# Overlapping the borders between four chained layers: quarters of the residual sum, the sigmoid and the gate product, and four expert units opened ahead of the routing weights

**Profile.** How to read it: one execution, slowest core, us unless ns; L and a number is a source line. 1 busy time by engine, 2 the same in 40 slices (tenths; PEclk the granted TensorE clock), 3 DMA queues, 4 the chain that set the end, 5 groups by cost and what they waited for, 6 DMA issues and landing times. The chain is left out here.

```text
span 1578.4 us, 23531 instructions
## 1 busy us (share of the span) xinstructions
PE 1452.6 (92%) x8504; PEld 820.1 (52%) x8504; DVE 1155.7 (73%) x2597; ACT 781.6 (50%) x1631; POOL 379.6 (24%) x339
## 2 busy tenths in 40 slices
PE   0687999999999999999999999987899999798998
PEld 0353755765665665575575575664344444344333
DVE  8879889798798888888898888754778878413112
ACT  4357567576676677667667667651221111111111
POOL 4030240150140140141131122151233333001222
PEclk9889999999999999999999999898999999898999
DMA  3000010010010000000000000002111110100111
GB/s 99 0 14 27 16 47 1 16 47 1 16 32 16 16 20 27 16 20 28 15 21 27 15 21 1 16 4 93 33 49 46 36 46 30 67 0 29 37 33 40
DMA packets 17825, 44.11 MB, mean 28 GB/s; under 512 B 3874, under 2 KB 9146, under 8 KB 16698
## 3 DMA queue, kind: packets, MB, share of 16 engines
q1 hardware_dynamic: 17722, 42.74, 8.2%
HBM read 40.63 MB, written 2.10 MB: 27 GB/s over the span
## 5 line engine op out<-in xcount | busy, mean ns | idle before, releaser
L1040 DVE SCALAR_TENSOR_TENSOR conv<-bank,taps,conv 128x510 f32<-128x510 f32 (+2 forms) x384 | 283.9, 743 | 34.9 <-ACT conv L797 25.2
L475 PE MATMUL bank<-rT,wf 128*128 128x512 f32 x512 | 259.0, 622 | 44.7 <-DVE rT L240 44.6
L1549 ACT ACTIVATE ffn_relu<-bank 128x512 f32<-128x512 f32 x100 | 59.7, 597 | 297.9 <-PE bank L1688 297.9
L1707 PE MATMUL bank<-ffn_weighted,ffn_chunk 128*128 128x512 f32 x400 | 190.7, 600 | 1.8 <-DVE ffn_weighted L1666 1.8
L1688 PE MATMUL bank<-rT,ffn_chunk 128*128 128x512 f32 x400 | 191.7, 604 | 0.0
L1666 DVE TENSOR_TENSOR ffn_weighted<-ffn_relu,bank 128x512 f32<-128x512 f32 x96 | 65.8, 687 | 145.5 <-POOL ffn_relu L1520 134.3
L1520 POOL TENSOR_TENSOR ffn_relu<-ffn_relu 128x512 f32<-128x512 f32 x96 | 107.5, 1119 | 247.3 <-ACT ffn_relu L1549 247.3
L475 PEld LDWEIGHTS bank<-rT,wf 128*128 128x128 f32 x512 | 91.7, 195 | 126.9 <-issue 121.1
L1270 POOL TENSOR_TENSOR sq<-sq,qsq 128x512 f32<-128x512 f32 x64 | 82.8, 1295 | 278.4 <-ACT sq L976 277.4
L1688 PEld LDWEIGHTS bank<-rT,ffn_chunk 128*128 128x128 f32 x400 | 77.3, 194 | 96.6 <-issue 96.5
L512 PE MATMUL bank<-zs,wo 128*128 128x512 f32 x256 | 120.8, 603 | 0.0
(11 more groups left out here) (273 smaller groups left out, 2758.3 us busy)
## 6 DMA issues: line engine op xcount, KB each, us to landing
ffn_chunk<-in_L_chunks_dram SPq DMA_DIRECT2D x25, 512.0 KB
wf<-in_wf_dram SPq DMA_DIRECT2D x8, 1024.0 KB, 4.9
wz<-in_wz_dram SPq DMA_DIRECT2D x8, 512.0 KB, 3.2
wo<-in_wo_dram SPq DMA_DIRECT2D x8, 512.0 KB, 3.3
ffn_spread<-in_L_spread_dram SPq DMA_DIRECT2D x33, 40.0 KB
m<-in_fT_dram SPq DMA_DIRECT2D x2, 512.0 KB, 5.0
xT<-in_xT_dram SPq DMA_DIRECT2D x1, 1024.0 KB, 8.7
slice<-in_fT_dram SPq DMA_DIRECT2D x8, 128.0 KB, 3.0
```

The costliest lines, as they stand in the source:

```text
L475: ins = pe.matmul(banks[bank_of(p, n)][:], wf[:, c, n // NH, :], rT[:, c, halves(n % NH)], start=(c == 0), stop=(c == CT - 1))
L1040: dve.scalar_tensor_tensor(acc[:, :, k:], src[:, :, 0:T - k], taps[:, n // NH, KS - 1 - k:KS - k], acc[:, :, k:], ALU.mult, ALU.add).then_inc(
L1707: last = pe.matmul(banks[4 + 2 * c + h][:], chunk[:, slot, CT + t, c * P:(c + 1) * P], hw[:, u, :], start=start, stop=stop, skip_group_che ...
```

**Old kernel.**

| what | value |
|---|---|
| time, median of 3 runs | 1584.22 us (1582.24 to 1587.15) |
| the profiled execution's own time | 1580.26 us |
| its span | 1578.4 us |
| TensorE matmul busy | 1452.6 us (92% of the span) |
| VectorE busy | 1155.7 us (73%) |
| ScalarE busy | 781.6 us (50%) |
| GpSimd busy | 379.6 us (24%) |
| mean granted TensorE clock | 0.974 |
| part one ends (its last sum of x) | about 1074 us |
| part two ends | about 1353 us |
| part three ends | about 1432 us |
| part four ends | about 1574 us, then the store |

**Task.**

```python
# every layer: x = x + layer(gate(x, side))
def gate(r, k, v, w, u, time_emb):            # k = v = the side input
    tf = sigmoid(sum(time_emb, -1)); decay = exp(-exp(w)) * (0.5 + 0.5 * tf)
    ek = exp(min(k, 30)); ekv = ek * v
    nf, df = scan(a = a * decay + ekv, b = b * decay + ek); nb, db = the same, reverse
    euk = exp(min(u + k, 30))
    num = nf + nb - ekv + euk * v; den = df + db - ek + euk
    return sigmoid(r) * (num / max(den, 1e-8)) * (0.8 + 0.2 * tf)

# layer one ends: out = norm(core) * silu(z); return out @ w_out
# layer two
scores = sigmoid(x @ gate_w.T); scores_b = scores + gate_bias
masked = where(in the best 4 of 8 groups, scores_b, -inf); top_idx = top_k(masked, 6)
topw = scores[top_idx] / (sum + 1e-20) * 2.5; w_dense = topw spread over 64 experts
h = relu(x @ w1)**2 * w_dense
out = h @ w2 + relu(x @ shared_up.T)**2 @ shared_down.T
# layer three
x, z = split(hidden @ W_in.T); x = x @ conv_w.T
out = ((x * D) * silu(z)) @ W_out.T
# layer four
top_vals, top_idx = top_k(x @ w_router, 2); w = softmax(top_vals) spread over 8 experts
out = sum over experts of (relu(x @ w_fc)**2 @ w_proj) * w
```

**Change tried.** The barrier between parts is split. An engine counts up when it has done its part (`arrive`) and waits for the others later (`depart`); between the two it already does the opening of the next part. VectorE adds the last results to `xT` in quarters (128 features by 512 tokens), ScalarE takes the sigmoid of each quarter as it is summed, and VectorE multiplies it with the gate (`border`). The last matmuls of part one and part three are ordered so that the quarters of the first half of the tokens come first, and the mixer goes through its units half by half. Buffers that the next part needs at once are put where the part before no longer reads them, and the weights of parts two, three and four are loaded ahead of the barrier or beside it (the mixer's weights during part two, by ScalarE's queue). TensorE makes the logits of the first half, one hidden unit, the logits of the second half, and another unit; it opens four units of weighted experts instead of two before it needs the weights. ScalarE's exponential for the gates of slice k+1 is placed behind unit 10 of its loop, that of slice 0 ahead of the loop. The output is stored in four quarters.

```diff
+
+    def features_read(sp):
+        sp.wait_ge(gram_full, NG * GK * B)
+        sp.wait_ge(qsq_ready, NG * 4)
+
+    def values_read(sp):
+        sp.wait_ge(z_ready, NG * NU)
         sp.wait_ge(gate_out, 16 * NG)
 
...
-        for u, b in enumerate((4, 5, 6, 7)):
+        for u in (0, 2, 1, 3):
             if u < 2:
                 pe.wait_ge(og_ready, NG * NU - 1 + u)
             else:
                 pe.wait_ge(ln_done, NG * NU - 3 + u)
             for v in range(GV):
-                output(NG - 1, u, b, v)
+                output(NG - 1, u, 4 + u, v)
 
...
         normalize(NG - 1, 7)
-        for u, b in enumerate((4, 5, 6, 7)):
-            add_output(NG - 1, u, b)
+
+    def last_sum(dve, k):
+
+        dve.wait_ge(out_full, (NG - 1) * 4 + k + 1)
+        return banks[4 + k // CT + NH * (k % CT)][:]
...
+def border(env, number, name, gate, sig, opened):
+
+
+    xT, rT, x_added = env["xT"], env["rT"], env["x_added"]
+    sig_ready, r_ready = env["sem"](name + "sig_ready"), env["sem"](name + "r_ready")
+
+    def place(k):
+        return k % CT, halves(k // CT)
+
+    def scalar(act):
+        for k in range(NH * CT):
+            c, h = place(k)
+            act.wait_ge(x_added, number * NH * CT + k + 1)
+            act.activation(sig[:, c, h], xT[:, c, h], ACT.Sigmoid).then_inc(sig_ready, 1)
+
+    def vector(dve, last_sum):
+        for h in range(NH):
+            for k in range(h * CT, h * CT + CT):
+                add_quarter(dve, env, k, last_sum)
+            for k in range(h * CT, h * CT + CT):
+                c, of = place(k)
+                opened(dve, k)
+                dve.wait_ge(sig_ready, k + 1)
+                dve.tensor_tensor(rT[:, c, of], sig[:, c, of], gate[:, c, of], ALU.mult).then_inc(r_ready, 1)
+
+    return dict(scalar=scalar, vector=vector, r_ready=r_ready)
+
+
+def add_quarter(dve, env, k, last_sum):
+    xT = env["xT"]
+    c, of = k % CT, halves(k // CT)
+    bank = last_sum(dve, k)
+    dve.tensor_tensor(xT[:, c, of], xT[:, c, of], bank, ALU.add).then_inc(env["x_added"], 1)
 
...
+    sig = side[:, 0:CT * NT].rearrange("p (c n) -> p c n", c=CT)
+    gate = side[:, CT * NT:].rearrange("p (c n) -> p c n", c=CT) if which == 0 else env["gates"][:, 1, :, :]
     NC = (NM + NS) // 2
-    LOGITS = 3
...
+    def gate_loaded(dve, k):
+        if which == 0 and k == 0:
+            dve.wait_ge(gate_in, 16)
+
+    start = border(env, 2 * which, name, gate, sig, gate_loaded)
+    r_ready = start["r_ready"]
+
+    def load(sp, c, slot, low=False):
+        sp.dma_start(chunk[:, slot, :, :],
+                     a[pre + "chunks"][ds(c, 1), :, :, :].rearrange("o p k n -> (o p) k n")).then_inc(chunk_in[slot], 16)
+        rows = a[pre + "spread"][ds(c, 1), :, :].rearrange("o e n -> (o e) n")
+        if not KB:
+            sp.dma_start(spread[:, slot, :], rows).then_inc(chunk_in[slot], 16)
+        else:
+            of, n = (rows[EA:E, :], E - EA) if low else (rows[0:EA, :], EA)
+            for i in range(3):
+                sp.dma_start(spread[i * n:(i + 1) * n, slot, :], of).then_inc(chunk_in[slot], 16)
+
+    def open_sync(sp):
+        if which == 0:
+            prior["features_read"](sp)
+        sp.dma_start(rw, a[pre + "router"].rearrange("(c p) e -> p c e", p=P)).then_inc(small_in, 16)
+        if which == 0:
+            sp.dma_start(bias, a["gate_bias"].partition_broadcast(P)).then_inc(small_in, 16)
+        load(sp, 0, 0)
+        load(sp, 1, 1)
+        if which == 0:
+            prior["values_read"](sp)
+            sp.dma_start(gate, env["gate_dram"]).then_inc(gate_in, 16)
+
     def sync(sp):
...
-    def scalar(act):
+    def scalar(act, ahead_of=None):
         def unit(n, slot):
             act.wait_ge(hidden_full, n + 1)
             act.activation(hr[:, slot, :], banks[slot % 2][:], ACT.Relu).then_inc(relu_done, 1)
 
-        for h in range(NH):
-            act.activation(sig[:, :, halves(h)], xT[:, :, halves(h)], ACT.Sigmoid).then_inc(sig_ready, 1)
+        for u in range(1 if which == 0 else 2):
+            unit(u, u)
         act.wait_ge(logits_full, 1)
         src = banks[LOGITS][:, 0:TT * E].rearrange("p (t e) -> p t e", t=TT)
         if which == 0:
             act.activation(sc[:], src, ACT.Sigmoid).then_inc(scores_ready, 1)
-            for u in range(UNWEIGHTED):
+            for u in range(1, UNWEIGHTED):
                 unit(u, u)
         else:
             act.wait_ge(sub_ready, 1)
-            act.activation(sc[:], sb_[:], ACT.Exp).then_inc(exp_ready, 1)
+            act.activation(sc[:], sb_[:], ACT.Exp).then_inc(scores_ready, 1)
         if KB:
 
-            for u in range(2):
+            for u in range(4):
                 unit(UNWEIGHTED + u, u)
             act.wait_ge(wT_full, 1)
             act.activation(wTb[:, 0:HALF], banks[0][0:KB, :], ACT.Copy)
@@ -1569,28 +1634,23 @@
 
         if late:
             late["scalar"](act)
-        before = 2 if KB else 0
+            ahead_of(act)
+        before = 4 if KB else 2
 
         def eight(k, n):
             for u in range(before, n):
                 unit(UNWEIGHTED + k * 8 + u, u % 4)
-                if late and u == 2:
-                    late["exp"](act, k)
-
+                if late and u == 10:
+                    late["exp"](act, k + 1)
+
+        if late:
+            late["exp"](act, 0)
         with act.Fori(0, NC // 2 - 1) as k:
             eight(k, 8 + before)
         eight(NC // 2 - 1, 8)
 
     def vector(dve):
         step = Chain(dve, dve_step)
-        for h in range(NH):
-            if which == 0:
-                dve.wait_ge(gate_in[h], 16)
-            dve.wait_ge(sig_ready, h + 1)
-            dve.tensor_tensor(rT[:, :, halves(h)], sig[:, :, halves(h)], gate[:, :, halves(h)],
-                              ALU.mult).then_inc(r_ready, 1)
-        if late:
-            late["total"](dve)
         dve.wait_ge(small_in, 16 * (2 - which))
         if which == 0:
...
             step(last)
+            late["total"](dve)
...
-        dve.wait_ge(acc_full, 1)
+
+    def last_sum(dve, k):
+
+        dve.wait_ge(acc_full, k // CT + 1)
+        return banks[4 + 2 * (k % CT) + k // CT][:]
+
+    def first_layer(pe, n, u, slot):
+
+        if not (isinstance(n, int) and n < 2):
+            pe.wait_ge(relu_done, n - 1)
+        t, h = u // 2, u % 2
         for c in range(CT):
-            for h in range(NH):
-                dve.tensor_tensor(xT[:, c, halves(h)], xT[:, c, halves(h)], banks[4 + 2 * c + h][:], ALU.add)
+            last = pe.matmul(banks[h][:], chunk[:, slot, c, t * P:(t + 1) * P], rT[:, c, halves(h)],
+                             start=(c == 0), stop=(c == CT - 1))
+        last.then_inc(hidden_full, 1)
+
+    def open_tensor(pe):
+        pe.wait_ge(small_in, 16 * (2 - which))
+        pe.wait_ge(chunk_in[0], ARRIVED)
+        for h in range(NH):
+            pe.wait_ge(r_ready, CT * (h + 1))
+            for tt in range(h * TT // NH, (h + 1) * TT // NH):
+                for c in range(CT):
+                    last = pe.matmul(banks[LOGITS][:, tt * E:(tt + 1) * E], rT[:, c, tt * P:(tt + 1) * P], rw[:, c, :],
+                                     start=(c == 0), stop=(c == CT - 1))
+            if h == NH - 1:
+                last.then_inc(logits_full, 1)
+            first_layer(pe, h, h, 0)
 
     def tensor(pe):
         def hidden(n, u, slot):
-
-            if not (isinstance(n, int) and n < 2):
-                pe.wait_ge(relu_done, n - 1)
-            t, h = u // 2, u % 2
-            for c in range(CT):
-                last = pe.matmul(banks[h][:], chunk[:, slot, c, t * P:(t + 1) * P], rT[:, c, halves(h)],
-                                 start=(c == 0), stop=(c == CT - 1))
-            last.then_inc(hidden_full, 1)
+            first_layer(pe, n, u, slot)
 
...
-            if u == 3:
-                last.then_inc(acc_full if stop else chunk_done, 1)
+            if stop:
+                last.then_inc(acc_full, 1)
+            elif u == 3:
+                last.then_inc(chunk_done, 1)
...
-        pe.wait_ge(small_in, 16 * (2 - which))
-        for tt in range(TT):
-            pe.wait_ge(r_ready, tt // (TT // NH) + 1)
-            for c in range(CT):
-                last = pe.matmul(banks[LOGITS][:, tt * E:(tt + 1) * E], rT[:, c, tt * P:(tt + 1) * P], rw[:, c, :],
-                                 start=(c == 0), stop=(c == CT - 1))
-        last.then_inc(logits_full, 1)
-
-        pe.wait_ge(chunk_in[0], ARRIVED)
-        for u in range(UNWEIGHTED):
-            hidden(u, u, 0)
-            if u >= 2:
+        if UNWEIGHTED:
+            for u in range(2, UNWEIGHTED):
+                hidden(u, u, 0)
                 second(u - 2, u - 2, 0, start=True)
-        if UNWEIGHTED:
             pe.wait_ge(chunk_in[1], ARRIVED)
-        for u in range(2):
+            for u in range(2):
+                hidden(UNWEIGHTED + u, u, FIRST)
+                second(u + 2, u + 2, 0)
+        for u in range(2, 4):
```

(204 more changed lines are left out.)

24 lines of the change are left out of this document (11 added, 13 removed).

**Estimate beforehand.** TensorE was taken to bound the kernel where the change acts, losing time at part hand-overs; 11.6, 9.5, 6.8 and 3 us made about 31, taken as 29 for possibly partial clock recovery, giving 1555 us, range 1547 to 1565.

**After the run.** The kernel now needs 1.6% less time.

The changed kernel takes 1558.91 us (median of 4 runs, 1557.71 to 1559.74), the kernel before 1583.23 us now that one more run has been added to its three. The ratio is 0.9841 with a 95% interval of 0.9822 to 0.9860: 24 us less. The profiled execution has a span of 1555.9 us (1578.4 before), a mean granted clock of 0.979 (0.974 before), and TensorE's matmuls are busy for 1448.4 us (1452.6).

A forecast was written before the change was run, and what follows sets the result against it.

The forecast's parts named there:

- Border one: Part one to two: 8.6 us gap, 3.4 slow clock, 3.69 us wait filled, 3.8 given back; 11.6 us gained.
- The step about the opened units: Border one: two more opened units (3.4 us) fill TensorE's 3.69 us wait before the transposes of the weights.
- Border two: Part two to the mixer: 6.4 us of gap, leaving 1.3 us, and 3.1 us of clock; 9.5 us gained.
- Border three: Mixer to part four: 3.3 us gap, 3 to 5 us clock, less a wait for the routing chain; 6.8 us.
- The end: Behind the last matmul: half of VectorE's 2.48 us of sums hidden, about as much of the store; 3 us.
- The way to the other side: Expert loop, first feed-forward part: TensorE waits some 1.1 us in each of 32 pairs, 35 us, ending at about 1590 us.

**Why the prediction was right on the time and wrong on where the clock comes back.**

The forecast was 1555 us in a range of 1547 to 1565, 29 us less than before. Measured were 1558.91 us, 24 us less.

**The main cause.** The gain is TensorE's idle time at the borders between the four layers, and the half clock that followed this idle time. Before, TensorE waited 8.65, 7.69 and 3.32 us at the three borders, and its next stretches ran at a granted clock of 0.50, 0.50 and 0.54. After, it waits 0.26, 1.71 and 0.26 us, at 1.00 behind each. Both halves of the change are needed for that. With the split barrier and the quarters but all loads behind the barrier the kernel took 1585.01 us, no gain at all: the waits came back as 8.95, 5.08 and 4.28 us, ended by DMAs or by a gate product that itself had waited for its load. With the early loads but a whole barrier it took 1578.27 us: now VectorE's and ScalarE's quarters stood behind TensorE's last matmul, with waits of 4.31, 3.65 and 4.25 us. The two losses, 26 and 19 us, add up to more than the 24 us of gain: the loads and the work on x run beside each other, so taking back either brings waits back at all three borders, and half clock behind them. What the quarters are worth alone, against sums of whole halves, was not tried.

**Border one, forecast 11.6 us, measured 8.7.** The gap closed (8.4 us), and the router matmuls and the units behind them ran at full clock: the first sixteen router matmuls took 1.97 us and the second sixteen 1.89, where all thirty-two had taken 7.06. The step about the opened units failed. The forecast let two more of them fill TensorE's 3.69 us wait for the routing weights (3.4 us) and gave back 3.8 us as waits, so that the waits grow by 0.4 us. The wait in front of the weights' transposes is still 3.31 us. Behind it come 1.38 us for the transposed weights, as before (1.39), and 3.43 us for the first weighted unit, where before a hidden unit and a wait of 1.71 us stood. That is 8.1 us of waits against 6.8, so they grew by 1.3. Behind them, 6.3 us ran at a clock of 0.61, where the kernel before had full clock; the forecast had no such term.

**Border two, forecast 9.5 us, measured 10.1 with the mixer's inner order.** This step was right: the wait went from 7.69 to 1.71 us (6.0), and the 64 matmuls of the mixer's first product from 30.77 to 27.70 us (3.1), at clock 1.00. The rest is mostly a wait of 0.94 us in front of the mixer's output product that is gone, which the forecast didn't count.

**Border three, forecast 6.8 us, measured 1.2.** This is the term that was mis-sized most. The gap closed by 3.1 us and the first hidden units ran at full clock, as said. It was given back behind them. Before, the hidden units at half clock lasted until the routing weights were ready, so TensorE did not wait for them and had its full clock again just then. After, TensorE did its four opened units by 1423.7 us and then waited 2.58 us and 1.37 us; the stretch behind ran at 0.56 for 8.6 us. The slow clock was not removed there but moved by one step. Besides, VectorE's chain from the logits to the weights grew from 6.4 us (1440.01 to 1446.40) to 8.0 us (1418.31 to 1426.29). Half of that shows in ScalarE's timeline of the changed kernel:

```profile
1420.31 0.60 ACT L1614 ACTIVATE ffn_relu<-bank 128x512 f32<-128x512 f32 x1 [2.85 <-PE bank L1749]
...
1420.92 1.28 ACT L1626 ACT_TABLE_LOAD   x1
1422.22 0.26 ACT L1626 ACTIVATE ffn_scores<-ffn_biased 128x64 f32<-128x64 f32 x1
```

The exponential's input was there at 1419.97 us, but ScalarE first took the relu of the second unit and then loaded its table, so the exponential ended 2.51 us behind its input; in the kernel before it was 1.64 us (1441.50 to 1443.14). Most of the other half is one step of VectorE, the product of the weights with the reciprocal of their sum, which took 0.82 us beside one of GpSimd's squares and 0.23 us before, where GpSimd was idle. Both are read from the traces and were not tried alone. The Trainium skill, page "ScalarE: Activation LUTs", section "What ACT_TABLE_LOAD costs", has about 1.28 us for the load and about as much again for a drain. The trace agrees with the first figure; a drain between load and exponential is not seen, where the gap is 0.02 us.

**The end, forecast 3 us, measured 3.1.** From the last matmul to the end of the span it was 6.9 us and is 3.8 us, with two of the four sums ahead of the last matmul's end and the store in quarters.

**What failed, in one step.** The sum counted slow clock only behind the old waits at the borders, and took it as gained. It had to be counted again behind every wait that stays. The forecast did take 2 us off its sum of 31 in case the clock recovered only in part; the two terms that came out short are 8.5 us short together, and the forecast range was wide enough for that. Two runs show the price of the clock. With matmuls that nobody reads put into the waits for the weights, ten calls in all in the two expert parts, the changed kernel took 1552.89 us, 6.0 us less, with the clock at 1.00 from the first border on, and 3.8 and 3.7 us gained in the two places. Some 1.5 of these 3.8 us come from the transposes in part two, which were slow before the change too (0.57, and 0.54 after it). With a whole barrier and its waits filled in the same way it took 1565.64 us, 12.6 us less than with them empty (11.4 by the ratios to the kernel before on the same chip), though no data came earlier. The Trainium skill, page "TensorE: Matmul & The Clock Gate", section "HAM oscillation — how this bites in real kernels", tells of a kernel in which a wait for a DMA in front of each batch of matmuls lets the engine fall back to its slow clock, so that the next batch starts cold. The traces agree, with 0.50 to 0.61 behind the waits here and 1.00 where the same waits are filled.

**The four opened units.** The forecast gave them part of border one's gain. With two opened instead of four, and the exponentials of the late gates placed as before, the kernel took 1557.99 us, the same within the intervals: 2.3 us less in part two and 3.1 us more in part four. In part two 1.7 us of it is that the routing weights are ready sooner: the two more units give GpSimd two more squares to do, and beside them VectorE's last steps towards the weights took 1.15 and 1.19 us instead of 0.43 and 0.35. The units that were to fill the wait made it longer. In part four 1.7 of the 3.1 us come from a stretch at a clock of 0.55 that stands ahead of the opened units and behind no longer wait, so that figure is no measure of them. The number of units and the place of the exponentials were changed together and not tried apart.

**The way to the other side.** A slower kernel was to come from the expert loop, with TensorE waiting some 1.1 us in each of 32 pairs of units. It did not come: no wait of TensorE shows there between 1117 and 1340 us except the 1.78 us in front of its last product, as before.

**What to carry to other kernels.**

Where one stage hands over to the next, early loads and an opened barrier have to be done together: either alone gave 0 and 7 of 24 us here. When a wait is shortened or moved, count TensorE's clock anew behind every wait that is left; waits of about 4 us cost about as much again in half-clock matmuls. Before work is put into a wait, ask whether it slows the engine that is being waited for: two more opened units lengthened the chain they were to hide by 1.7 us in part two, and bought nothing that shows in the kernel's time. Where nothing useful is left to do, matmuls that nobody reads were worth 6 us.

**What was not expected of the hardware.**

A wait of 4.31 us was enough to bring the granted clock from 1.00 to 0.53 in the stretch behind it, nearly as far as one of 8.65 us had (0.50). In part two of the changed kernel TensorE had a row of short waits and short work (3.31, 1.38 and 3.43 us of waiting between 1098.8 and 1111 us): the transposes ran at 0.54, the two short matmuls at 1106.95 us at 1.00, and the 6 us of full work behind the last wait at 0.61. A fall without a longer wait was seen once, to 0.55 for 3.3 us, and stays unexplained. Matmuls whose result is overwritten keep the clock at 1.00: the extra work cost no time that could be seen, and gave back 6.0 us in one kernel and 12.6 us in another. And some of VectorE's steps took about three times as long while GpSimd squared a unit: 1.15 us for a cast that took 0.43 us with GpSimd idle.
